# Two groups of matmuls change place in TensorE's order within the attention slot

### Which function is being tuned?

```python
q = silu_conv(h @ wq, conv_q); k = silu_conv(h @ wk, conv_k); v = silu_conv(h @ wv, conv_v)
g = -exp(A_log)[:, None] * softplus(h @ f_a @ f_b + dt_bias)
beta = sigmoid(h @ b_w)
q = l2norm(q) * HD ** -0.5; k = l2norm(k)          # per head and token
def step(St, inp):                                 # over the 256 tokens
    qt, kt, vt, gt, bt = inp
    St = St * exp(gt)[..., None]
    err = einsum('bhk,bhkv->bhv', kt, St)
    St = St + bt[..., None, None] * kt[..., None] * (vt - err)[..., None, :]
    return St, einsum('bhk,bhkv->bhv', qt, St)
o = rmsnorm(o * sigmoid(h @ g_a @ g_b)) * onorm_w
x = x + o @ wo
x = x + (silu(h2 @ w1) * (h2 @ w3)) @ w2           # h2 = rmsnorm(x)
x = layernorm(x0 + x);  x = layernorm(x + ternary_ffn(x))
```

### Which lines change?

In the slot of TensorE `project(0, f)` moves from behind `inverse_xt(6, o)` to between `inverse_p(2, b)` and `pairs_level(3, b)`. `sums(m)` moves from ahead of `inverse_p(4, b)` to behind `project(1, f)`. The lists of the other engines, all waits, and the prologue of the pipeline stay as they are.

```diff
                 if outp:
                     inverse_xt(6, o)
-                if front:
-                    project(0, f)
                 if drain:
                     keep_warm(pe, 2, PJ[0], ident)
                 if outp:
                     turn_k(o)
...
                 if back:
                     inverse_p(2, b)
+                if front:
+                    project(0, f)
+                if back:
                     pairs_level(3, b)
                     inverse_xt(2, b)
...
                 if outp:
                     outputs(o)
-                if middle:
-                    sums(m)
                 if back:
                     inverse_p(4, b)
                 if front:
                     project(1, f)
+                if middle:
+                    sums(m)
                 if back and drain:
                     keep_warm(pe, 2, PJ[0], ident)
                 if back:
                     pairs_level(5, b)
```

### What did one profiled run look like?

One profiled execution on the slowest core, in us unless ns is written; L12 is line 12 of the kernel. 1 busy time (PEld: TensorE's weight loads), 2 busy tenths in 40 slices (PEclk: granted clock), 3 DMA queues, 4 the chain that ended last, 5 costly groups with the idle time before them and its releaser, 6 DMA issues. The chain is left out here.

```text
span 569.0 us, 26901 instructions; the slowest of 8 cores (558.8 to 569.0 us)
## 1 busy us (share of the span) xinstructions
PE 504.6 (89%) x11542; PEld 419.3 (74%) x11542; DVE 390.8 (69%) x1026; ACT 288.7 (51%) x703; POOL 235.0 (41%) x320
## 2 busy tenths in 40 slices
PE   6876989899988999698989897979998989898995
PEld 6765777787776877687877776868787768787883
DVE  1885759878866889487877798867786845423344
ACT  3723446864635476555555577645564553342110
POOL 3043353454544553354545435635563663310000
PEclk9958879979998999899999999999998987999999
DMA  5994011121212111212021111111100000000000
GB/s 154 279 307 123 4 31 57 30 69 31 68 32 77 32 59 30 65 34 68 32 77 32 60 30 56 34 60 31 59 13 22 3 24 2 3 1 2 0 1 18
DMA packets 23686, 30.03 MB, mean 53 GB/s; under 512 B 4688, under 2 KB 16144, under 8 KB 23568
## 3 DMA queue, kind: packets, MB, share of 16 engines
q1 hardware_dynamic: 23568, 28.31, 16.5%
HBM read 28.04 MB, written 0.26 MB: 50 GB/s over the span
## 5 line engine op out<-in xcount | busy, mean ns | idle before, releaser
L1364 POOL TENSOR_TENSOR ksuf<-ksuf,totals 128x256 f32<-128x256 f32 x96 | 67.5, 704 | 193.5 <-PE bank L440 193.5
L1078 DVE SCALAR_TENSOR_TENSOR conv<-bank,conv_all,conv 128x253 f32<-128x253 f32 (+2 forms) x288 | 124.6, 474 | 7.9 <-issue 0.4
L386 PE MATMUL bank<-hT,w_qkv 128*128 128x256 f32 x384 | 101.0, 409 | 2.8 <-issue 2.4
L1125 DVE TENSOR_TENSOR kq<-kq,totals 128x512 f32<-128x512 f32 x96 | 74.2, 773 | 15.9 <-PE bank L440 15.9
L386 PEld LDWEIGHTS bank<-hT,w_qkv 128*128 128x128 f32 x384 | 72.5, 198 | 14.2 <-issue 3.1
L440 PE MATMUL bank<-kq,ksuf 128*32 128x32 f32 (+2 forms) x2944 | 69.6, 209 | 6.3 <-issue 5.8
L440 PEld LDWEIGHTS bank<-kq,ksuf 128*32 128x32 f32 (+1 forms) x2944 | 53.8, 118 | 24.7 <-issue 21.2
L806 ACT ACTIVATE conv<-bank,conv_all 128x256 f32<-128x256 f32 x96 | 40.1, 471 | 38.4 <-PE bank L386 38.0
L851 ACT ACTIVATE X_low<-bank 128x64 f32<-128x64 f32 x64 | 14.4, 225 | 63.8 <-PE bank L497 63.8
L497 PE MATMUL bank<-X_low,IP_low 32*32 32x16 f32 x2048 | 31.2, 182 | 17.4 <-issue 11.8
L1144 DVE COPY_PREDICATED low<-masks_low,bank 128x128 f32<-128x128 int32 x80 | 27.9, 349 | 21.5 <-PE bank L440 21.5
(11 more groups left out here) (158 smaller groups left out, 1024.7 us busy)
## 6 DMA issues: line engine op xcount, KB each, us to landing
w_qkv<-in_w_qkv SPq DMA_DIRECT2D x48, 256.0 KB, 3.8
w_o<-in_wo SPq DMA_DIRECT2D x16, 256.0 KB, 2.8
w<-in_w SPq DMA_DIRECT2D x3, 1024.0 KB, 12.6
g_b<-in_g_b SPq DMA_DIRECT2D x16, 128.0 KB, 2.1
f_b<-in_f_b SPq DMA_DIRECT2D x13, 128.0 KB, 3.9
gate_T<-in_gate SPq DMA_DIRECT2D x1, 704.0 KB, 15.9
up_T<-in_up SPq DMA_DIRECT2D x1, 704.0 KB, 10.5
down_T<-in_down SPq DMA_DIRECT2D x1, 640.0 KB, 10.4
```

Of the source, the lines that this page charges most:

```text
L386: mm = pe.matmul(projected(i, s)[:, e * S:(e + 1) * S], w_qkv[:, s % 2, i, k, e * HD:(e + 1) * HD], hT[:, k, :], start=(k == 0), stop=(k = ...
L1078: op = dve.scalar_tensor_tensor(out=acc, in0=projected(i, s)[:, e * S:(e + 1) * S - back], scalar=conv_all[:, i, head, TAPS - 1 - back:TAP ...
L1125: dve.tensor_tensor(view, view, tot.unsqueeze(1).unsqueeze(3).to_broadcast([P, 2, r, m]), ALU.mult).then_inc(kq_up, 1)
L1364: pool.tensor_tensor(view, view, right.unsqueeze(2).to_broadcast([P, right.shape[1], m]), ALU.mult).then_inc(ks_up, 1)
```

### What were the times without the change?

| | before |
|---|---|
| time, median of 3 executions | 582.28 us (578.76 to 586.54) |
| span of the profiled execution, slowest core (3) | 569.0 us |
| spans of the 8 cores | 558.8 to 569.0 us |
| mean granted TensorE clock, dies 0 and 1 | 0.956, 0.954 |
| PE busy (matmul) | 504.6 us, 89% |
| VectorE busy | 390.8 us, 69% |
| ScalarE busy | 288.7 us, 51% |
| GpSimd busy | 235.0 us, 41% |
| idle time of PE between 200 and 400 us by the view of waits | 17.8 us, of it 13.2 us "issue" and 4.6 us for VectorE |

### What happened to the run time?

Change in run time: +2.1%.

The changed kernel takes 592.5 us (median of 4, 589.9 to 596.7) where the kernel before takes 581.8 us (median of 4). The ratio is 1.0208, with a 95% interval of 1.0134 to 1.0283: slower by 11 to 12 us. The time forecast was 585 us; the measured one lies inside the range. The interval reaches to both sides of 1.02, so it stays open whether the case "within 2%" or the case "slower by over 2%" came true.

What follows compares the result with a forecast made beforehand. TensorE was taken to bound the slot. New waits of +1.0 and +1.0 us, less roughly 0.8 for issue and 1.0 for later waits, left +0.2 us per slot, about +3 us over 14 slots: 585 us, range 574 to 601 us.

Steps and rivals of the forecast that it cites:

- within 2%: Outcome for the whole kernel: time within 2% of the kernel before; chance 0.68, and the forecast of 585 us falls here.
- slower by over 2%: Outcome for the whole kernel: time more than 2% above the kernel before; chance 0.22.
- TensorE bounds the slot, and only its waits can move the time: In the slot of the change, TensorE is busy 89% of the span; its work stays, so only waits matter.
- About 1 us of new waiting per slot where the k projection stood: At the first `inverse_p`: without the projection of k, TensorE waits for VectorE's level 1, about 1 us more per slot.
- About 1 us of new waiting per slot for the tanh: Before the projection of q: without the sums ahead, TensorE waits 1.0 us for the gate's tanh, per slot.
- Roughly 0.8 us per slot come back as issue time: In the middle of the next level: TensorE's 0.80 us issue loss may shrink after a pause; roughly 0.8 us back.
- Another 1.0 us per slot comes back from shorter waits at later levels: At later levels: the moved projection of k covers part of VectorE's level 2 latency; shorter waits return 1.0 us per slot.
- VectorE has 1.49 us of waiting ahead of its level 5 that takes the late sums in: On VectorE ahead of level 5: sums end later than its norms want, but 1.49 us of waiting can absorb this.
- The strongest way to the other side: At the next slot's first level: late sums delay VectorE, pauses return nothing, +1.5 us in 14 slots, 603 us; no separate chance.

### Why was the prediction half right: the first move paid for itself, the second did not?

The kernel became 2.1% slower (581.8 to 592.5 us, ratio interval 1.013 to 1.028), and the main cause is the second move, the sums behind the projection of q: TensorE now stands before that projection until ScalarE has made the gate's tanh, 10.4 us in all (mean of the cores), where it did not wait before. The first move makes 16.1 us of new waits in the changed kernel, but 8.3 us of issue time and 3.8 us of shorter waits come back, and that return is had once for both moves.

With the move of the k projection alone the time did not change (ratio 0.997, 0.991 to 1.003); its interval and that of both moves (1.013 to 1.028) do not meet, so what is lost comes with the second move. With the move of the sums alone the kernel took 595.4 us against 584.6 us, without an interval. With both moves, a second buffer that lets the gate's tanh start without waiting for VectorE's output of the step before, and ScalarE's tanh ahead of its scaling of the output weights, the wait was gone and the ratio was 0.989 (0.983 to 0.995); the same buffer and order of ScalarE without the two moves give 0.994 (0.990 to 0.999).

Step by step:

- **TensorE bounds the slot, and only its waits can move the time.** Right. Its busy time stayed (499.0 and 501.0 us, mean of the cores), its idle time rose from 65.5 to 79.9 us, and the mean span by 16.5 us.
- **About 1 us of new waiting per slot where the k projection stood.** Right in size: with this move alone `turn_k`, `first_u` and the first `inverse_p` waited 13.6 us more, which over 14 slots is 0.97 us. The prediction had put it all at the first `inverse_p`; more than half was at `turn_k` and `first_u`, which wait for VectorE's scaled v and ScalarE's last copy of X. With both moves it was 16.1 us, 1.15 us per slot.
- **About 1 us of new waiting per slot for the tanh.** Nearly right: 10.4 us as a mean over the cores, 0.74 us per slot over 14 slots; on the slowest core ten slots waited, 1.1 us at most.
- **Roughly 0.8 us per slot come back as issue time.** Nearly right for what it covers: 33.1 us before, 24.8 after, 0.6 us per slot. With the k projection moved alone it was 9.3 us. Both moves together got no more back than this one.
- **Another 1.0 us per slot comes back from shorter waits at later levels.** This is the term of the sum that failed. The waits for VectorE's `X_low` and `IP_low` fell from 7.5 to 3.7 us, 0.27 us per slot, and the term had no row behind it. The missing 0.73 us per slot are 10 us over 14 slots; the forecast missed by 7.5 us. With what was measured the sum is 1.15 + 0.74 - 0.59 - 0.27 = 1.03 us per slot, 14.4 us in all, which is what TensorE's idle time grew by, where the forecast had 0.2 us per slot.
- **VectorE has 1.49 us of waiting ahead of its level 5 that takes the late sums in.** This failed too: the slack was about a third of it. The 1.49 us were read in one slot, in which TensorE had just lost 1.0 us to issue; over 13 slots on each of 8 cores the median is 0.55 us. In the changed kernel VectorE's reciprocal in the norms stands 4.97 us after the end of the outputs instead of 3.95 us (medians), VectorE waits 18.1 us for the sums instead of 1.6, and its level 5 starts 0.77 us later. Whether this cost TensorE anything is not shown: in the changed kernel no wait of it leads to that level or to the spread of X behind it, and the stretch from the outputs to the next slot's gate grew by 0.70 us, no more than the wait for the tanh in it (10.4 us over 13 slots, 0.80 us).
- **The strongest way to the other side: the pauses give nothing back, since VectorE, made late by the sums, is late further on; 603 us.** Near in size and not in mechanism. The slot grew by 1.34 us (28.75 to 30.09), near the 1.5 us of that sentence. But 8.3 us of issue time were given back, and the waits at the next slot's first level were only 2.5 us longer with both moves than with the first alone (`turn_k` and `first_u` 10.2 against 8.9 us, first `inverse_p` 8.4 against 7.2 us). That the time landed between the forecast and this case owes something to luck.

Whether late norms cost by themselves was tried with both moves, the freed tanh, and the sums put later still. Behind pairs level 5 the ratio went from 0.989 to 1.011 without any wait for the tanh; behind `inverse_xt(4)` it was 1.028. In both, TensorE's fifth `inverse_p` waited 3.5 and 5.8 us for ScalarE's spread of X, which comes after the norms on VectorE. But issue time went up by 11.1 us in the first, and the second waits 8.6 us more for `IP_low`, so not all of their loss is the norms'. Shown is that the loss comes with the second move, on top of the first, and that it goes when the wait for the tanh goes. That wait also makes the norms late: with the tanh freed the reciprocal stands at 4.05 us after the outputs, nearly where it was. So the two were never apart in a kernel as good as the one before, and whether the late norms add to the 10.4 us of the wait stays open.

### What carries over to other kernels?

In an engine's fixed order, a block that seems movable may be filler for a latency on another engine: before moving it, ask what its next neighbour waits for, and if something waits, free that (here a second buffer for the tanh and its earlier place on ScalarE, 3% on the new order) rather than only reorder. Read slack from the median of many slots, never from one, above all not from a slot with a stall in it. And price what "comes back" only where a row shows it, and once, not for each of two moves: waits made by one move and returned at its new place cancelled here to 0.3%, inside the noise, while a place in between, which covered the wait at the first `inverse_p`, cost 1.2% (0.1 to 2.4%).

### What did the runs show of the hardware?

The idle time that the profile calls issue is the largest single loss of TensorE here, 33.1 us of the 65.5 us idle before, and it depends on the order of the same instructions: 17.7 to 36.6 us across the nine kernels. Much of it comes at regular distances. In the kernel before, on core 3, the trace holds 23590 instructions of TensorE (weight loads, matmuls and those of its sequencer), and its weight loads meet 42 such stalls over 0.5 us. Counted in these instructions, 512 lie between the stalls at 310.81 and 319.37 us, 257 from there to 324.01 us, 256 between those at 377.47 and 381.42 us. Numbered from 0 and divided by 256, 24 of the 42 leave the remainder 187 or 188; on the other cores it is 26 to 32 of 41 to 48, with the same two remainders. In the changed kernel these are fewer, 14 to 20 on a core. The three between 310 and 325 us:

```profile
310.81 0.17 PEld L497 LDWEIGHTS bank<-X_low,IP_low 32*32 32x32 f32 x9 [0.89 <-issue]
...
319.37 0.11 PEld L407 LDWEIGHTS bank<-q_silu,ksuf 128*32 128x32 f32 x1 [0.64 <-issue]
...
324.01 0.19 PEld L440 LDWEIGHTS bank<-kq,ksuf 128*64 128x64 f32 x3 [1.09 <-issue]
```

The queue that carries instructions moved 1.51 MB in 92 packets, 16.4 KB each, and the 23590 instructions are 92 blocks of 256. The Trainium skill, "Runtime: NRT & Kernel Launch", section "Instruction fetch mechanics", says that an engine's instructions are streamed in blocks of 16 KiB, 256 instructions each, and that the cost of crossing a block is mostly hidden. The block size agrees with these packets and distances. The second part holds here for most blocks and not for all: some 68 of the 92 on core 3 show no stall over 0.5 us at that place, and 24 do, of up to 2.7 us, in a kernel with many runs of small matmuls (32 weight loads and 32 matmuls in 0.46 us). That these stalls are the fetch of the next block is an inference from the distances. Whether a large group among the small ones helps it to catch up is open: two places of the k projection fit (between pairs levels 23.8 us of issue time, ahead of them 30.1 us), but the two kernels with both moves and two buffers that differ only in the sums ahead of or behind pairs level 5 have the same large groups and 17.7 and 28.8 us.
